# One unit behind instead of two: a pre-LN decoder layer whose weight stream runs in another order

## The chip, the cores and the metric

The kernel runs on the 8 cores of one Trainium2 chip. Each core computes one batch element, with all weights, and exchanges nothing with the others. The time of an execution is that of the slowest core, in microseconds (us) of the device. A time given for a kernel is the median of several executions.

## What is computed

Per batch element, x is 128 x 512 and the context 128 x 512, all fp32. Cut to what matters:

```python
x = x + attn(layernorm(x), w1, w2, b2, sparse_mask)      # gelu(x @ ((w1.T @ w2.T) * mask) + b2)
x = x + xattn(layernorm(x), ctx, mask, ...)
x = x + ffn(layernorm(x), weight, bias, lora...)

# xattn: 32 heads of 128, hs = its input
xn = rmsnorm(hs) * ln_weight
h_q, h_k, h_v = xn @ w_q.T, ctx @ w_k.T, ctx @ w_v.T     # each 128 x 4096
score = softmax(where(m, h_q @ h_k.T + position_bias, -inf))
out = (score @ h_v).reshape(128, 4096) @ w_out.T
return hs + out
```

The four matrices w_q, w_k, w_v and w_out are 4096 x 512 each, 8 MB apiece. In the given inputs the mask lets only some of the last 32 keys through, and the program then takes a plan for those keys alone.

## The kernel before

Sections in order: the first block's matrix and its product (until about 35 us), then the cross attention, then the last block. The cross attention is what the change touches. The plan used here, `fast`, handles four heads at a time over 32 keys; such a group is a unit, and there are 8 (0 to 7). The other plan, `full`, handles one head over 128 keys and isn't taken with these inputs. The same functions serve both.

The heads are never projected to queries. For a unit, TensorE projects the context to keys (`project`, L684, 16 matmuls, which the trace shows as 32), which are copied to `k_rows` by VectorE, transposed (`turn`, L574) and copied back to `k_turned`. The keys times the query weights give `g_ps` (`by_weights`, L719; 128 x 512). VectorE copies that to `g_rows` (L512), TensorE transposes it in four pieces (L574), ScalarE copies it to `g_turned` (L383), and the product with `q_turned` (the normed x, transposed) gives the scores (L780). VectorE adds the bias, takes the maximum and subtracts it (L529 to L533), ScalarE takes the exponential (L385), VectorE sums and scales (L535 to L540), TensorE transposes the probabilities (L760), ScalarE copies them to `prob_turned` (L380). Values are projected like keys (L684) into `v_ps`, copied to `v_rows` and `v_turned` by ScalarE, and their product with the output weights gives `vo_ps` (`by_weights`, L719), copied to `vo_rows` (L392, ScalarE; by quarters at L399 and L521). At last `vo_rows` times `prob_turned` is added up over all units in two banks (`add_unit`, L735).

The weights come in 32 chunks of 1 MB (128 x 2048 fp32), one of each kind `k`, `q`, `v`, `o` per unit. `stream_order` sets in which order they lie in memory, are loaded by SyncE into a ring of 12 slots (`RING`), and are used by TensorE. SyncE issues chunk n when the semaphore `chunk_used` says that chunk n - 12 was used; TensorE counts it up in the matmuls that follow (`frees`). The last two chunks, outputs of units 6 and 7, are loaded in quarters of 256 KB (one quarter of the output columns each, `last_in`).

TensorE's order is written out by hand. A pass u of the loop in `attention` does keys of unit u + 1, the query product and scores of unit u, and for the unit v = u - lag (lag is 2) the turning of the values and the output product; the additions in it are those of unit v - 1. Behind the loop, `last_by_weights` and `add_last` do units 6 and 7 by quarters, 8 products and 8 additions in turn. The rest of the kernel (residual, layernorm, the last product in three split parts, L647 and L656) follows.

Of the kernel before, what the change touches and what calls it, by code (L numbers as in the profile page):

```python
# [15 lines left out]
P = 128  # L29
# [10 lines left out]
def stream_order(chunks):  # L40


    order = [("k", 0)]
    for n in range(chunks + 2):
        order += [(kind, m) for kind, m in (("k", n + 1), ("q", n), ("v", n - 1), ("o", n - 2)) if 0 <= m < chunks]
    return order


def build(nc, x, keep_mask, w12, sparse_mask, b2, stream, ctx_tail, ctx_all, bias_tail, bias_all, ln_weight,
# [12 lines left out]
    fast = Plan(keys=TAIL, heads=4, per_chunk=1, units=CHUNKS, lag=2, prob_slots=3)  # L62
    full = Plan(keys=P, heads=1, per_chunk=4, units=HEADS, lag=8, prob_slots=9)

    with ExitStack() as ctx:
# [83 lines left out]
        last_in = [[sem(f"last_in{w}_{c}") for c in range(DC)] for w in range(2)]  # L149
# [74 lines left out]
        def _(sp):  # L224
# [10 lines left out]
            for n in range(len(ORDER)):  # L235
# [3 lines left out]
                if n < len(ORDER) - 2:  # L239
                    sp.dma_start(weights[:, n % RING, :], stream[n]).then_inc(weights_in[n % RING], 16)  # L240
                else:

                    for c in range(DC):
                        quarter = slice(c * D, (c + 1) * D)
                        sp.dma_start(weights[:, n % RING, quarter],
                                     stream[n][:, quarter]).then_inc(last_in[n - len(ORDER)][c], 16)
# [85 lines left out]
        def _(act):  # L332
# [32 lines left out]
            def attention(plan):  # L365
# [5 lines left out]
                for u in range(plan.units + plan.lag - 1):  # L371
# [14 lines left out]
                    n = new_chunk(plan, v + 1)  # L386
# [8 lines left out]
                n = new_chunk(plan, plan.units - 1)  # L395
                for w in range(2):
                    for c in (0, 2):
                        act.wait_ge(last_vo_done, DC * w + c + 1)
                        act.copy(vo_rows[:, cols(c)], last_vo_ps[c][:, cols(c)]).then_inc(last_vo_copied[c], 1)  # L399
                        if n is not None and (w, c) == (0, 0):  # L400
                            act.wait_ge(v_turn_done, n + 1)
                            act.copy(v_turned[:, n % 2, 0:plan.per_chunk, :].rearrange("p j t -> p (j t)"),
                                     v_ps[:, 0:width]).then_inc(v_turn_copied, 1)
# [16 lines left out]
        def _(dve):  # L420
# [70 lines left out]
            def attention(plan):  # L491
# [26 lines left out]
                for w in range(2):  # L518
                    for c in (1, 3):
                        dve.wait_ge(last_vo_done, DC * w + c + 1)  # L520
# [50 lines left out]
        def _(pe):  # L571
# [91 lines left out]
            def attention(plan):  # L663
# [77 lines left out]
                for u in range(plan.units + plan.lag - 1):  # L741
# [24 lines left out]
                    if v == 1:  # L766
                        begin_x2()
# [144 lines left out]
```

## Time and profile before

| | us |
|---|---|
| median of 3 runs | 136.63 |
| lowest and highest | 134.87, 137.12 |
| the profiled execution, its own time | 133.79 |
| its span on the slowest core | 132.0 |
| its spans on the 8 cores | 129.9 to 132.0 |
| TensorE busy in the span | 103.9 (79%) |
| VectorE, ScalarE busy | 41.9, 28.0 |
| moved by the transfer engines | 39.28 MB, 298 GB/s |

The span reaches from the first to the last instruction of a core; the execution's own time has 1.8 us more around it. Busy times are sums over one core. TensorE's clock has two levels, 1.2 and 2.4 GHz; the granted clock is shown as a share of the higher.

### The profile page before, as it was taken

How to read it: one execution, taken by the hardware profiler on the slowest of the kernel's cores; microseconds unless marked ns; L12 is line 12 of the kernel's file. 1: busy time of each engine (PE TensorE's matmuls, PEld its weight loads, DVE VectorE, ACT ScalarE, POOL GpSimd, SP SyncE). 2: the span in 40 equal slices, each digit the busy share in tenths (PEclk: the TensorE clock that was granted, in tenths of full speed). 3: DMA queues.
4: the chain of work that ended last, by engine and by line, in shares of the span. 5: the costliest groups of instructions: out<-in, count | busy, mean ns of one | idle time of the engine just before them, and what ended most of it. 6: DMA issues, size and time to landing. Idle time of an engine off the chain costs nothing.

```text
span 132.0 us, 2347 instructions; the slowest of 8 cores (129.9 to 132.0 us)
## 1 busy us (share of the span) xinstructions
PE 103.9 (79%) x978; PEld 61.7 (47%) x978; DVE 41.9 (32%) x119; ACT 28.0 (21%) x69; POOL 13.8 (10%) x30
## 2 busy tenths in 40 slices
PE   0599999999505756987888998989379928996991
PEld 0244543433204412937363965747235604763690
DVE  0400156057860102252535062533102312310252
ACT  0320100051470001012133132322101221232320
POOL 3030000006777000000000000000000000000060
PEclk9999999999996555579999999999855995999999
DMA  3986999999999999999999999999999999997002
GB/s 101 292 252 171 316 393 312 350 340 335 338 363 330 338 335 360 325 350 328 340 345 328 345 323 345 333 325 343 343 343 330 318 303 348 305 264 284 30 0 79
DMA packets 8162, 39.28 MB, mean 298 GB/s; under 512 B 1394, under 2 KB 1778, under 8 KB 4180
## 3 DMA queue, kind: packets, MB, share of 16 engines
q1 hardware_dynamic: 7440, 38.87, 88.4%
q10 hardware_dynamic: 708, 0.22, 0.9%
q8 instruction: 9, 0.15, 0.5%
q14 instruction: 5, 0.04, 0.2%
HBM read 38.82 MB, written 0.26 MB: 296 GB/s over the span
## 4 chain that ended last, share of the span: by engine, by line
PE 57%; DMA 27%; issue 7%; DVE 5%; ACT 1%; SPq 0%; DVEq 0%
DMA weights<-stream 24%; PE bank L581 12%; PE bank L684 10%; PE bank L719 10%; PE bank L574 5%; PE bank L780 5%; PE bank L735 4%; DMA w_sb<-w 3%; PE bank L600 3%; PE bank L611 3%; PE bank L606 3%; DVE g_rows L512 3%; ACT g_turned L383 1%; PE bank L595 1%; PE bank L656 1%
## 5 line engine op out<-in xcount | busy, mean ns | idle before, releaser
L684 PE MATMUL bank<-weights,ctx_tail_sb 128*32 128x128 f32 x512 | 21.1, 311 | 10.2 <-issue 7.6
L684 PEld LDWEIGHTS bank<-weights,ctx_tail_sb 128*32 128x32 f32 x512 | 16.1, 124 | 15.2 <-issue 13.3
L581 PE MATMUL bank<-w_sb 128*128 128x512 f32 x32 | 16.6, 680 | 4.6 <-DMA w_sb<-w 4.6
L719 PE MATMUL bank<-weights,k_turned 128*32 128x512 f32 x64 | 11.7, 790 | 3.0 <-DMA weights<-stream 3.0
L581 PEld LDWEIGHTS bank<-w_sb 128*128 128x128 f32 x32 | 6.9, 221 | 12.9 <-issue 8.2
L780 PE MATMUL bank<-g_turned,q_turned 128*128 128x128 f32 x64 | 9.8, 301 | 2.1 <-ACT g_turned L383 2.1
L719 PE MATMUL bank<-weights,v_turned 128*32 128x128 f32 (+1 forms) x112 | 9.7, 417 | 1.4 <-DMA weights<-stream 1.4
L735 PE MATMUL bank<-prob_turned,vo_rows 128*128 128x128 f32 x64 | 10.3, 290 | 0.0
L324 POOL TENSOR_TENSOR x_lo<-x_turned,x_hi 128x256 fp32r<-128x256 f32 x2 | 1.5, 732 | 84.1 <-ACT x_hi L416 84.1
L780 PEld LDWEIGHTS bank<-g_turned,q_turned 128*128 128x128 f32 x64 | 8.6, 208 | 3.0 <-ACT g_turned L383 1.8
L512 DVE COPY g_rows<-bank 128x512 f32<-128x512 f32 x8 | 5.5, 692 | 12.7 <-PE bank L719 12.7
L529 DVE TENSOR_TENSOR score<-bank,bias_tail_sb 128x128 f32<-128x128 f32 x8 | 2.3, 292 | 22.6 <-PE bank L780 22.6
L735 PEld LDWEIGHTS bank<-prob_turned,vo_rows 128*128 128x128 f32 x64 | 8.7, 200 | 1.4 <-issue 1.2
L574 PE MATMUL bank<-ident,g_rows 128*128 128x128 f32 x32 | 6.6, 342 | 3.3 <-DVE g_rows L512 3.3
L383 ACT COPY g_turned<-bank 128x512 f32<-128x512 f32 x8 | 4.7, 587 | 19.6 <-PE bank L574 19.6
L496 DVE COPY k_rows<-bank 128x128 f32<-128x128 f32 x8 | 2.3, 290 | 14.8 <-PE bank L684 14.8
L574 PEld LDWEIGHTS bank<-ident,g_rows 128*128 128x128 f32 x32 | 4.2, 169 | 5.5 <-DVE g_rows L512 5.5
L385 ACT ACTIVATE score<-score 128x128 f32<-128x128 f32 x8 | 2.5, 312 | 19.7 <-DVE score L533 19.7
L574 PEld LDWEIGHTS bank<-ident,k_rows 128*128 128x128 f32 x8 | 1.2, 155 | 8.8 <-DVE k_rows L496 5.5
L317 POOL TENSOR_TENSOR ffn_w_lo<-ffn_w,ffn_w_hi 128x512 fp32r<-128x512 f32 x4 | 4.9, 1265 | 1.6 <-ACT ffn_w_hi L363 1.6
L266 POOL TENSOR_TENSOR numbers<-numbers 128x1 f32<-128x1 f32 x4 | 2.2, 555 | 27.1 <-DVE numbers L431 26.7
L380 ACT COPY prob_turned<-bank 128x128 f32<-128x128 f32 x8 | 2.1, 267 | 13.5 <-PE bank L760 13.5
(103 smaller groups left out, 106.8 us busy)
## 6 DMA issues: line engine op xcount, KB each, us to landing
weights<-stream SPq DMA_DIRECT2D x30, 1024.0 KB, 23.3
w_sb<-w SPq DMA_DIRECT2D x4, 512.0 KB, 7.2
weights<-stream SPq DMA_DIRECT2D x8, 256.0 KB, 23.4
sp_mask<-sparse_mask SPq DMA_DIRECT2D x1, 1024.0 KB, 15.0
ffn_w<-ffn_weight SPq DMA_DIRECT2D x1, 1024.0 KB, 17.0
bias_tail_sb<-bias_tail SPq DMA_DIRECT2D x1, 512.0 KB, 19.3
x_rows<-x SPq DMA_DIRECT2D x1, 256.0 KB, 4.5
out<-gelu_rows SPq DMA_DIRECT2D x2, 128.0 KB, 1.8
```

The costliest lines, as they stand in the source:

```text
L317: pool.tensor_tensor(ffn_w_lo[:, c, :], ffn_w[:, c, :], f32(ffn_w_hi[:, c, :]), ALU.subtract).then_inc(ffn_w_lo_done, 1)
L383: act.copy(g_turned[:], g_turn_ps[:]).then_inc(g_turn_copied, 1)
L512: dve.tensor_copy(g_rows[:], g_ps[:]).then_inc(g_copied, 1)
L574: t = pe.transpose(dst[:, cols(c)], src[:, cols(c)], ident[:])
L581: mm = pe.matmul(mix_ps[c][:], w12_sb[:, d, 0, cols(c)], w12_sb[:, d, 1, :], start=d == 0, stop=d == DC - 1)
L600: mm = pe.matmul(y_ps[:], x_turned[:, c, :], mix[:, c, :], start=False, stop=c == DC - 1)
L606: pe.matmul(lora_ps[c][:], lora_a_sb[0:RANKS, cols(c)], lora_b_sb[0:RANKS, :], start=True, stop=True).then_inc(lora_done, 1)
L611: mm = pe.matmul(center_ps[:], mean_of[:], ffn_w[:, c, :], start=c == 0, stop=c == DC - 1)
L684: mm = pe.matmul(dst[group_rows(j), 0:P], ctx_of[:, c, :], w[:, c, j, :], start=c == 0, stop=c == DC - 1)
L719: mm = pe.matmul(dst[group_rows(j), at], rows[:, group_rows(j)], w[:, j, of_axis, :], start=True, stop=True)
L735: return pe.matmul(x2_turn_ps[c // 2][:, cols(c % 2)], vo_rows[:, cols(c)], prob_turned[:, v % plan.prob_slots, :], start=False, stop=v == ...
L780: mm = pe.matmul(s_ps[:, 0:P], q_turned[:, c, :], g_turned[:, cols(c)], start=c == 0, stop=c == DC - 1)
```

## The change

The order of the stream becomes: next keys, queries, output of the unit behind, values. Written out, before and after:

```text
before  k0 | k1 q0 | k2 q1 v0 | k3 q2 v1 o0 | ... | k7 q6 v5 o4 | q7 v6 o5 | v7 o6 | o7
after   k0 | k1 q0 v0 | k2 q1 o0 v1 | ... | k7 q6 o5 v6 | q7 o6 v7 | o7
```

With it the lag falls from 2 to 1. In a pass the order of TensorE's and ScalarE's work follows the stream: output product and additions of unit v behind the scores of unit u, then the values of unit u. Only the last output chunk is loaded and used by quarters; that of unit 6 is used whole inside the loop. The probabilities of unit 7 are turned inside the last pass. `new_chunk(plan, v + 1)` gives way to `ended_chunk(plan, u)`, which is a chunk's number when the unit is its last. The core of the diff:

```diff
-    for n in range(chunks + 2):
-        order += [(kind, m) for kind, m in (("k", n + 1), ("q", n), ("v", n - 1), ("o", n - 2)) if 0 <= m < chunks]
+    for n in range(chunks + 1):
+        order += [(kind, m) for kind, m in (("k", n + 1), ("q", n), ("o", n - 1), ("v", n)) if 0 <= m < chunks]
...
-    fast = Plan(keys=TAIL, heads=4, per_chunk=1, units=CHUNKS, lag=2, prob_slots=3)
+    fast = Plan(keys=TAIL, heads=4, per_chunk=1, units=CHUNKS, lag=1, prob_slots=2)
...
+        def ended_chunk(plan, u):
+
+            return u // plan.per_chunk if 0 <= u < plan.units and (u + 1) % plan.per_chunk == 0 else None
...
-                if n < len(ORDER) - 2:
+                if n < len(ORDER) - 1:
                     sp.dma_start(weights[:, n % RING, :], stream[n]).then_inc(weights_in[n % RING], 16)
...
-                    n = new_chunk(plan, v + 1)
+                    if 0 <= v < plan.units - 1:
+                        act.wait_ge(vo_done, v + 1)
+                        act.copy(vo_rows[:], vo_ps[:]).then_inc(vo_copied, 1)
+                    if plan is fast and u == plan.units - 1:
+                        act.wait_ge(prob_turn_done, u + 1)
+                        act.copy(prob_turned[:, u % plan.prob_slots, :], prob_turn_ps[:, 0:P]).then_inc(prob_turn_copied, 1)
+                    n = ended_chunk(plan, u)
                     if n is not None:
                         act.wait_ge(v_done, n + 1)
                         act.copy(v_rows[:, 0:width], v_ps[:, 0:width]).then_inc(v_copied, 1)
-                    if 0 <= v < plan.units - 2:
-                        act.wait_ge(vo_done, v + 1)
-                        act.copy(vo_rows[:], vo_ps[:]).then_inc(vo_copied, 1)
...
-                    m = new_chunk(plan, v + 1)
-                    if m is not None:
-                        values(m)
-                    if 0 <= v < plan.units - 2:
+                    if 0 <= v < plan.units - 1:
                         m = new_chunk(plan, v)
                         if m is not None:
                             pe.wait_ge(v_turn_copied, m + 1)
-                        if v >= 1:
-                            pe.wait_ge(vo_copied, v)
                         by_weights(vo_ps, "o", v_turned, v).then_inc(vo_done, 1)
...
+                        if v == 0:
+                            begin_x2()
+                        pe.wait_ge(prob_turn_copied, v + 1)
+                        pe.wait_ge(vo_copied, v + 1)
+                        for c in range(DC):
+                            add_unit(v, c)
+                    if plan is fast and u == plan.units - 1:
+                        turn_prob(u)
+                    m = ended_chunk(plan, u)
+                    if m is not None:
+                        values(m)
```

On TensorE, one full pass of the loop. Before, from the key projection of the next unit on (in before `turn` is L574, `project` L684, `by_weights` L719, additions L735, scores L780):

```order
306 L684 MATMUL bank<-weights,ctx_tail_sb 32x128 x16
307 L574 MATMUL bank<-ident,v_rows 128x128
308 L719 MATMUL bank<-weights,k_turned 32x512 x4
309 L574 MATMUL bank<-ident,k_rows 128x128
310 L760 MATMUL bank<-ident,score 128x128
311 L574 MATMUL bank<-ident,g_rows 128x128 x4
312 L735 MATMUL bank<-prob_turned,vo_rows 128x128 x4
313 L780 MATMUL bank<-g_turned,q_turned 128x128 x4
314 L684 MATMUL bank<-weights,ctx_tail_sb 32x128 x16
315 L719 MATMUL bank<-weights,v_turned 32x512 x4
```

After (there `turn` is L565, `project` L675, `by_weights` L710, the probabilities' turn L732, additions L726, scores L767; x32 is the projection of values and that of the next keys in one row):

```order
300 L675 MATMUL bank<-weights,ctx_tail_sb 32x128 x32
301 L565 MATMUL bank<-ident,v_rows 128x128
302 L710 MATMUL bank<-weights,k_turned 32x512 x4
303 L565 MATMUL bank<-ident,k_rows 128x128
304 L732 MATMUL bank<-ident,score 128x128
305 L565 MATMUL bank<-ident,g_rows 128x128 x4
306 L767 MATMUL bank<-g_turned,q_turned 128x128 x4
307 L710 MATMUL bank<-weights,v_turned 32x512 x4
308 L726 MATMUL bank<-prob_turned,vo_rows 128x128 x4
```

The additions moved from between the turns of g_rows and the scores to behind the output product whose copy they read.

On TensorE, the end of the attention before, from the output product of unit 5 on:

```order
323 L719 MATMUL bank<-weights,v_turned 32x512 x4
324 L574 MATMUL bank<-ident,v_rows 128x128
325 L760 MATMUL bank<-ident,score 128x128
326 L735 MATMUL bank<-prob_turned,vo_rows 128x128 x4
327 L684 MATMUL bank<-weights,ctx_tail_sb 32x128 x16
328 L719 MATMUL bank<-weights,v_turned 32x128 x8
329 L574 MATMUL bank<-ident,v_rows 128x128
330 L735 MATMUL bank<-prob_turned,vo_rows 128x128
331 L719 MATMUL bank<-weights,v_turned 32x128 x4
332 L735 MATMUL bank<-prob_turned,vo_rows 128x128
```

And after, from the last query product on:

```order
311 L710 MATMUL bank<-weights,k_turned 32x512 x4
312 L732 MATMUL bank<-ident,score 128x128
313 L565 MATMUL bank<-ident,g_rows 128x128 x4
314 L767 MATMUL bank<-g_turned,q_turned 128x128 x4
315 L710 MATMUL bank<-weights,v_turned 32x512 x4
316 L726 MATMUL bank<-prob_turned,vo_rows 128x128 x4
317 L732 MATMUL bank<-ident,score 128x128
318 L675 MATMUL bank<-weights,ctx_tail_sb 32x128 x16
319 L565 MATMUL bank<-ident,v_rows 128x128
320 L710 MATMUL bank<-weights,v_turned 32x128 x8
321 L726 MATMUL bank<-prob_turned,vo_rows 128x128
322 L710 MATMUL bank<-weights,v_turned 32x128 x4
```

The output product of unit 6 (row 315) is whole now and stands ahead of the last values' projection (318) and turn (319); four quarter products stand behind that turn instead of seven or eight.

On ScalarE, the last pass before and after. Before:

```order
203 L385 ACTIVATE score<-score 128x128
204 L389 COPY v_rows<-bank 128x128
205 L392 COPY vo_rows<-bank 128x512
206 L376 COPY v_turned<-bank 128x128
207 L380 COPY prob_turned<-bank 128x128
208 L389 COPY v_rows<-bank 128x128
209 L399 COPY vo_rows<-bank 128x128
```

After:

```order
208 L376 ACTIVATE score<-score 128x128
209 L379 COPY vo_rows<-bank 128x512
210 L382 COPY prob_turned<-bank 128x128
211 L386 COPY v_rows<-bank 128x128
212 L390 COPY v_turned<-bank 128x128
213 L395 COPY vo_rows<-bank 128x128 x2
```

The copy of vo_rows stands directly behind the exponential now, that of the last values behind both.

## Rows read from the trace of the kernel before

**Rows 1.** The page: span, and the transfer engines' busy tenths in 40 slices

```profile
span 132.0 us, 2347 instructions; the slowest of 8 cores (129.9 to 132.0 us)
...
DMA  3986999999999999999999999999999999997002
```

**Rows 2.** Windows: length, busy of PE PEld DVE ACT POOL, clock, transfer share, GB/s

```profile
123.00:123.50 0.50, 0.50 (x10) 0.20 (x9) 0.00 (x0) 0.15 (x1) 0.00 (x0) 1.00 0.14 53
123.50:124.00 0.50, 0.50 (x10) 0.36 (x10) 0.29 (x1) 0.00 (x0) 0.00 (x0) 1.00 0.00 0
```

**Rows 3.** Timeline, core 3, behind the stream's last waits: start, us, instruction, idle before

```profile
120.01 0.42 PE L719 MATMUL bank<-weights,v_turned 128*32 128x128 f32 x8 [1.20 <-DMA weights<-stream]
...
120.36 0.33 PE L574 MATMUL bank<-ident,v_rows 128*128 128x128 f32 x1
...
120.73 0.27 ACT L402 COPY v_turned<-bank 128x128 f32<-128x128 f32 x1 [1.56 <-PE bank L574]
...
124.72 0.42 PE L719 MATMUL bank<-weights,v_turned 128*32 128x128 f32 x8
```

**Rows 4.** Windows of core 3 from 88 to 120 us

```profile
88.00:95.00 7.00, 4.57 (x60) 3.31 (x61) 1.94 (x8) 1.64 (x4) 0.00 (x0) 1.00 0.99 339
95.00:102.00 7.00, 6.09 (x50) 3.39 (x51) 1.18 (x3) 0.57 (x3) 0.00 (x0) 0.51 1.01 341
...
105.90:108.30 2.40, 0.10 (x1) 0.01 (x1) 0.11 (x1) 0.67 (x2) 0.00 (x0) 1.00 0.94 294
108.30:112.00 3.70, 3.30 (x15) 1.56 (x16) 0.69 (x1) 0.31 (x2) 0.00 (x0) 0.54 1.00 346
...
116.00:120.00 4.00, 2.69 (x49) 2.14 (x49) 0.06 (x1) 1.26 (x5) 0.00 (x0) 1.00 0.92 266
```

**Rows 5.** Timeline of core 2: the output product of unit 5

```profile
114.32 1.06 PE L719 MATMUL bank<-weights,v_turned 128*32 128x512 f32 x8 [0.87 <-DMA weights<-stream]
```

**Rows 6.** Timeline of core 7: output product of unit 5, last values' projection

```profile
114.74 1.06 PE L719 MATMUL bank<-weights,v_turned 128*32 128x512 f32 x8 [1.56 <-DMA weights<-stream]
...
118.05 1.08 PE L684 MATMUL bank<-weights,ctx_tail_sb 128*32 128x128 f32 x32 [0.38 <-DMA weights<-stream]
```

**Rows 7.** Timeline of core 3: the pass of the last query chunk

```profile
108.32 1.69 PE L719 MATMUL bank<-weights,k_turned 128*32 128x512 f32 x8 [2.32 <-DMA weights<-stream]
...
110.80 1.12 PE L574 MATMUL bank<-ident,g_rows 128*128 128x128 f32 x4 [0.38 <-DVE g_rows L512]
111.71 1.22 PE L735 MATMUL bank<-prob_turned,vo_rows 128*128 128x128 f32 x8
```

**Rows 8.** Chain that ended last, core 3: start, us, engine, line

```profile
59.50 0.59 ACT g_turned L383
...
78.94 1.07 PE bank L719 x8
...
80.78 0.66 PE bank L574 x4
81.44 0.89 PE bank L735 x8
82.33 0.94 PE bank L780 x8
83.27 1.01 PE bank L684 x32
84.28 0.86 PE bank L719 x8
...
86.27 0.99 PE bank L719 x5
```

**Rows 9.** Timeline of core 3: behind the last scores, VectorE and ScalarE

```profile
113.86 0.29 DVE L529 TENSOR_TENSOR score<-bank,bias_tail_sb 128x128 f32<-128x128 f32 x1 [3.11 <-PE bank L780]
...
114.83 0.31 ACT L385 ACTIVATE score<-score 128x128 f32<-128x128 f32 x1 [2.29 <-DVE score L533]
```

**Rows 10.** Transfer issues: KB each, median us from issue to landing

```profile
weights<-stream SPq DMA_DIRECT2D x30, 1024.0 KB, 23.3
```

More of the change, by code:

```diff
@@ L148, in build @@
         weights_in = [sem(f"weights_in{i}") for i in range(RING)]
-        last_in = [[sem(f"last_in{w}_{c}") for c in range(DC)] for w in range(2)]
+        last_in = [sem(f"last_in{c}") for c in range(DC)]
         out_stored = sem("out_stored")
@@ L245, in _ @@
                         sp.dma_start(weights[:, n % RING, quarter],
-                                     stream[n][:, quarter]).then_inc(last_in[n - len(ORDER)][c], 16)
+                                     stream[n][:, quarter]).then_inc(last_in[c], 16)
                 if n == 0:
@@ L389, in attention @@
                         act.copy(v_rows[:, 0:width], v_ps[:, 0:width]).then_inc(v_copied, 1)
-                    if 0 <= v < plan.units - 2:
-                        act.wait_ge(vo_done, v + 1)
-                        act.copy(vo_rows[:], vo_ps[:]).then_inc(vo_copied, 1)
[L395 to L403, printed above, removed]
+                if plan is fast:
+                    n = plan.units - 1
+                    act.wait_ge(v_turn_done, n + 1)
+                    act.copy(v_turned[:, n % 2, 0, :], v_ps[:, 0:width]).then_inc(v_turn_copied, 1)
+                for c in (0, 2):
+                    act.wait_ge(last_vo_done, c + 1)
+                    act.copy(vo_rows[:, cols(c)], last_vo_ps[c][:, cols(c)]).then_inc(last_vo_copied[c], 1)
             general = branch(act)
@@ L516, in attention @@
                         softmax(plan, u)
-                for w in range(2):
-                    for c in (1, 3):
-                        dve.wait_ge(last_vo_done, DC * w + c + 1)
-                        dve.tensor_copy(vo_rows[:, cols(c)], last_vo_ps[c][:, cols(c)]).then_inc(last_vo_copied[c], 1)
+                for c in (1, 3):
+                    dve.wait_ge(last_vo_done, c + 1)
+                    dve.tensor_copy(vo_rows[:, cols(c)], last_vo_ps[c][:, cols(c)]).then_inc(last_vo_copied[c], 1)
             def softmax(plan, u):
@@ L808, in attention, with last_by_weights, add_last @@
+                def last_by_weights(c):
+                    by_weights(last_vo_ps[c], "o", v_turned, plan.units - 1, c).then_inc(last_vo_done, 1)
+                def add_last(c):
+                    pe.wait_ge(last_vo_copied[c], 1)
+                    return add_unit(plan.units - 1, c)
+                if plan is fast:
+                    turn_values(plan.units - 1)
                 pe.wait_ge(g_turn_copied, plan.units)
                 pe.wait_ge(prob_turn_copied, plan.units)
-                m = new_chunk(plan, plan.units - 1)
@@ L833, in attention @@
+                last_by_weights(3)
+                add_last(2)
                 pe.wait_ge(ffn_w_lo_done, DC)
@@ L835, in attention @@
                 forward(0, 0, (hi_hi,))
-                add_last(1, 3).then_inc(x2_turn_done, 1)
+                add_last(3).then_inc(x2_turn_done, 1)
             general = branch(pe)
```

54 lines of the change are left out of this document (13 added, 41 removed).

## The prediction

> **What bounds the kernel now.** I read the page's slices first. The transfer engines are at nine tenths or more from the fifth of 40 slices to the 36th, 7 tenths in the next, and then stop [rows 1]. So for most of the span the stream of 32 weight chunks sets the pace, and nothing that a compute engine saves in the middle can show. That leaves the two ends of the stream to look at: whether it can run dry, and what happens once it has ended.
>
> The windows at the end give the second: the transfer engines are busy at a share of 0.14 from 123.0 to 123.5 us and at 0.00 from then on [rows 2]. TensorE last waits for the stream at 120.01 (second quarter of the output chunk of unit 6). Behind that it works without a gap through the seven quarter products and their additions, and the last quarter product, of unit 7, starts at 124.72 [rows 3]. So that product starts some 1.2 us after the last bytes. It is TensorE's work on two output chunks that is late there, not the data. From 124.72 to the end of the span are 7.3 us (132.0 less 124.72), which the change leaves as they are.
>
> **The part that is to gain.** Of the two output chunks at the end only one is left, so four quarter products and four additions go from behind the stream's end. If nothing else held TensorE, the last quarter product could start as its data land, between 123.5 and 124.0 [rows 2]; I take 123.8, as the notice of a landing comes behind its bytes. That would be 124.72 less 123.8, 0.9 us saved. It is the bound from below, unless the stream itself ends earlier: four of eight quarter transfers become one of full size. In the window from 116 to 120 in which the quarters came, the rate was 266 GB/s at a share of 0.92, against 339 at 0.99 from 88 to 95 [rows 4]. What 4 us lack at that rate is 0.29 MB, or 0.9 us at 339 GB/s. Half of it, 0.4 us, might come back with half of the quarters, all of it at most: a gain of 1.3 us, or 1.8.
>
> **The part that costs.** The order of the stream moves the last query chunk two places back: before it is 27th of 32 (behind it came the values of unit 6, an output, the last values and two outputs), after it is 29th, followed by one output, the last values and the last output. Where a core waited for the 29th and the 30th chunk the trace has their landing: core 2 had the 29th at 114.32, core 7 at 114.74 and the 30th at 118.05, so 3.3 us a chunk [rows 5, 6]. On core 3 the 27th was waited for until 108.32 [rows 7]; 6.6 us later is 114.9. I take 114.6, in the middle of 114.3 and 114.9.
>
> From that landing on the changed program is one chain, since a unit's output product now follows in the same pass, one unit behind instead of two. I add it up with rows at the full clock [rows 8]:
> - query product 1.07 (as 78.94 to 80.01), copy of g_rows with its hand-overs 0.76 (80.01 to 80.78), four turns 0.66, copy of g_turned 0.59 and 0.06, scores 0.94, and 0.1 until their last result is there (110.80 and 1.12 against 111.71 shows such an overlap [rows 7]): 4.2, ends at 118.8.
> - the output product of unit 6 runs behind the scores and ends 0.86 later. Its copy, however, stands behind the exponential in ScalarE's queue. In the trace the exponential starts 0.97 us after VectorE's first step on the scores (113.86 to 114.83) and takes 0.31 [rows 9], so it ends 1.3 us after the scores, at 120.1; then the copy, of the shape of g_turned's, 0.59: 120.8. TensorE waits about 1.0 us for it. Before, other work stood there.
> - additions of unit 6, 0.89; turn of the last probabilities, 0.3 (the form at 120.36 [rows 3]); projection of the last values, 1.01: 122.95. The last values (31st chunk, two behind) have landed by 114.9 + 6.6 = 121.5, so they don't hold this.
> - copy of v_rows 0.3, turn and copy of v_turned 0.64 (120.36 to 121.00 [rows 3]), hand-over: the first quarter product of unit 7 starts at about 123.95.
> - from there, in the new order, first to last quarter product: two products at once (2 x 0.36), then addition, product, addition, 0.42 + 0.36 + 0.42: 1.9 to 2.0. The last quarter product starts at 125.9.
>
> Against 124.72 that is 1.2 us later, not earlier. With the landing at 114.3 and 0.2 less for hand-overs it is 0.7; with 114.9 and a little more for them 1.6. The wait that was the last one, for TensorE's queue of quarter products, is replaced by the chain from the last query chunk.
>
> **The clock.** A chain of this kind leaves TensorE idle in pieces. In the trace the granted clock fell to 0.5 behind the stretches in which TensorE waited: 0.10 us busy in the 2.4 us from 105.9, then 0.54 of the clock until 112.0; before that 4.57 of 7.0 us busy from 88 to 95, with two empty microseconds at its end, then 0.51 until 102 [rows 4].  After the change TensorE waits for the values of unit 6 to be turned and then for the last query chunk with nothing to fill in (about 1.0 to 1.5 us), and again at each copy of the chain. In the 11.4 us from 114.6 to 126 the products above add up to some 7.5 us, a share of 0.66, close to the 4.57 of 7.0. Not every core will fall to 1.2 GHz there, but the time is that of the slowest of eight. The price is read from the pass of the last query chunk in the trace, which had such a stretch: product 1.69 against 1.07, turns 1.12 against 0.66, additions 1.22 against 1.06 [rows 7, 8], together 1.2 us. I take one such stretch, 1.2 us, on the slowest core; bounds are 0 and three of them.
>
> The Trainium skill's page "TensorE: Matmul & The Clock Gate", section "HAM oscillation — how this bites in real kernels", describes a kernel in which each wait for a transfer throttles the array, so that the next tile starts cold. The trace agrees with it at 95 and at 108 us [rows 4]; by that rule the last pass would be cold on most cores, which is my forecast and the slow rival below.
>
> **Whether the stream can run dry.** SyncE issues chunk n once chunk n - 12 is free, and a full-size chunk takes 23.3 us from issue to landing in the median [rows 10], seven chunks' time, so seven are in flight. The new pass is longer while TensorE is behind the stream (in the chain until the product at 86.27): it was 7.3 us a pass (78.94 to 86.27 [rows 8]), and gets the wait for the copy (1.0) and, at the copy of g_turned, loses the additions that covered it (0.6): 8.9 us, for four chunks that take 13.2 us to arrive. TensorE so catches up one to two passes later, but chunks are freed in time. I cost it at nothing; if the cover were gone, each microsecond of it would be one of the total. The removed semaphores and four issues of SyncE's lie beside transfers: nothing.
>
> **The sum.** The profiled execution took 133.79 us, of which 132.0 are span. 133.79 + 1.2 + 1.2 = 136.2. The median of the runs shown is 136.63, 2.8 us above that execution, and they spread from 134.87 to 137.12; the same 2.4 us on the median give 139.0. A measurement of this kernel can tell about 2% (2.7 us) from no change.
>
> **Rivals.**
> 1. No low stretch in the last pass: the chain alone, 0.7 to 1.6 us, about 137.9. For it: the products at 114.32, 114.74 and 118.05 took 1.06 to 1.08, all at the full clock [rows 5, 6]. Against: dense work stood ahead of those.
> 2. Clearly slower. The clock stays at 1.2 GHz through the last pass, up to the first quarter products of unit 7, as it did from 95 to 102 (0.51 [rows 4]). Then scores (0.94), output product (0.86), additions (0.89) and projection (1.01) are up to twice as long, as 1.2 is half of 2.4 GHz: 3.7 us more, of which the exponential hides the output product's 0.86. That is 1.2 + 1.2 + 2.8 = 5.2 at the most; I take 4.0, as the dense product-and-projection stretches bring the clock back: 140.6. It decides when the stretch begins before the last scores and lasts through the output product.
> 3. Faster. The last quarter's landing, not the chain, sets the end. It would need the last query chunk 2 us earlier than read, or the copy of vo_rows not behind the exponential. Gain 0.9, with an earlier end of the stream up to 1.8: 135.3. The DMA page of the skill ("DMA: Bandwidth & Descriptors", section "Rules for kernel authors") prefers transfers of at least 1 MiB; one more of them here speaks for this rival.
> 4. The change does nothing that shows, because the slowest core's end comes from something else: the spans of the eight cores lie between 129.9 and 132.0 [rows 1], so this is inside the range.
>
> **How the numbers follow.** Forecast 0.40 (138.2 to 139.9), rival 1 with 4 together 0.24, rival 2 0.24, rival 3 0.12. Over 2% slower are rival 2 and a third of the forecast's range: 0.38. Over 2% faster is the far end of rival 3: 0.04. Within 2%: 0.58. The range leaves out half of rival 3 and the top of rival 2: 135.3 to 141.3.
>
> **What would show it.** In the changed profile the last query product should start at 114 to 115 us, TensorE should wait about 1 us for the copy of vo_rows in each pass, the first quarter product of unit 7 should wait for the copy of v_turned and not for the stream, and the last should start 1 us or more later than 124.72. If it waits for the stream instead, the chain is wrong and rival 3 is right. If the clock is 1.00 on all cores from 112 us on, the second term is wrong. If the transfer share dips before 110 us, the stream ran dry and all of this is too low.

## The result: 139.24 us, against 135.77 before

| | before | changed |
|---|---|---|
| median of 10 runs, us | 135.77 | 139.24 |
| lowest and highest | 134.2, 138.66 | 136.84, 150.12 |
| ratio, 95% interval | | 1.0227 [1.0142, 1.0312] |

The change makes the kernel slower by some 2.3%; the interval reaches to both sides of 2%. Ratios and intervals, here and below, compare only fast executions (none that is over 1.5% above the fastest of its kernel, or has one half of the chip behind the other), while the medians take in all; the profiled execution of the changed kernel (140.01 us) is a slow one, so rows of a second profile, of a fast one, stand beside it. So differences are read from the ratios: 2.27% of 135.77 us are 3.1 us, where the medians differ by 3.5. The second profile is of the same kernel on another chip (139.1 us on its slowest core). The profile before was itself 2 us below the median of its kernel.

In the first profile the spans of the cores lie far apart, 130.9 to 138.2, where before they lay within 2.1 us. That is the first thing to see: the slowest core has something that the others have less of.

The page of the changed kernel, the slices that answer to [rows 1], with the granted clock and TensorE's busy share above:

```profile
span 138.2 us, 2291 instructions; the slowest of 8 cores (130.9 to 138.2 us)
...
PE   0699999999027879698878696796745797776791
...
PEclk9999999999975777999999999999996555999999
DMA  3996999999999999999999999999999999810002
```

A slice is 3.5 us here, 3.3 before. The stream still runs without a gap: nine tenths until the 34th slice, 8 in the 35th (which ends at 120.9 us), 1 in the 36th. TensorE is busy at 6 to 7 tenths from slice 34 to 38, and the clock is at half in the four slices ahead of the stream's end, from 104 to 117.5 us.

The end of the stream in windows of the slowest core (columns as in [rows 2], to which they answer):

```profile
121.00:122.00 1.00, 0.65 (x4) 0.41 (x4) 0.00 (x0) 0.31 (x1) 0.00 (x0) 1.00 0.43 158
...
123.00:123.50 0.50, 0.50 (x9) 0.38 (x11) 0.00 (x0) 0.00 (x0) 0.00 (x0) 1.00 0.06 25
...
124.00:124.50 0.50, 0.48 (x8) 0.00 (x0) 0.43 (x2) 0.00 (x1) 0.00 (x0) 1.00 0.00 0
```

The last bytes come by 124 us, as before, 7 us ahead of this core's last quarter product at 130.95.

TensorE's timeline on core 0, whose clock stayed at 1.00 here, and which answers to [rows 3] and [rows 7]:

```profile
102.71 1.07 PE L710 MATMUL bank<-weights,k_turned 128*32 128x512 f32 x8 [1.85 <-DMA weights<-stream]
...
111.85 1.06 PE L710 MATMUL bank<-weights,k_turned 128*32 128x512 f32 x8
...
113.73 0.66 PE L565 MATMUL bank<-ident,g_rows 128*128 128x128 f32 x4 [0.55 <-DVE g_rows L504]
115.06 1.16 PE L767 MATMUL bank<-g_turned,q_turned 128*128 128x128 f32 x8 [0.68 <-ACT g_turned L374]
116.15 1.07 PE L710 MATMUL bank<-weights,v_turned 128*32 128x512 f32 x8
118.16 1.13 PE L726 MATMUL bank<-prob_turned,vo_rows 128*128 128x128 f32 x8 [0.94 <-ACT vo_rows L379]
...
119.33 1.08 PE L675 MATMUL bank<-weights,ctx_tail_sb 128*32 128x128 f32 x32
120.80 0.33 PE L565 MATMUL bank<-ident,v_rows 128*128 128x128 f32 x1 [0.39 <-ACT v_rows L386]
121.68 0.64 PE L710 MATMUL bank<-weights,v_turned 128*32 128x128 f32 x16 [0.56 <-ACT v_turned L390]
...
123.69 0.43 PE L710 MATMUL bank<-weights,v_turned 128*32 128x128 f32 x8
```

Every wait from 111.85 on is for a copy, none for the stream. The last pass is the chain that was forecast: 9.83 us from the last query product to the first quarter product, and 2.01 more to the last one. These numbers are the same to 0.02 us on all eight cores. Core 0 got its weights early in this execution, so its chain ended early too. On core 3, the slowest:

```profile
102.66 1.08 PE L675 MATMUL bank<-weights,ctx_tail_sb 128*32 128x128 f32 x32 [1.86 <-DMA weights<-stream]
...
105.47 1.93 PE L710 MATMUL bank<-weights,k_turned 128*32 128x512 f32 x8 [1.47 <-DMA weights<-stream]
...
110.00 2.08 PE L767 MATMUL bank<-g_turned,q_turned 128*128 128x128 f32 x8 [0.68 <-ACT g_turned L374]
112.01 1.94 PE L710 MATMUL bank<-weights,v_turned 128*32 128x512 f32 x8
114.74 2.04 PE L726 MATMUL bank<-prob_turned,vo_rows 128*128 128x128 f32 x8 [0.80 <-ACT vo_rows L379]
...
119.09 1.06 PE L710 MATMUL bank<-weights,k_turned 128*32 128x512 f32 x8
...
128.94 0.65 PE L710 MATMUL bank<-weights,v_turned 128*32 128x128 f32 x16 [0.56 <-ACT v_turned L390]
```

The last pass itself is again 9.85 us (119.09 to 128.94). But the pass before it, from the query product of unit 6 at 105.47, took 13.6 us instead of 9.1 on core 0 (102.71 to 111.85): most products in it take nearly twice as long. TensorE came to the last query product late and didn't wait for its chunk. When that chunk lands shows where a core waited for both query chunks, as core 1 did:

```profile
103.41 1.08 PE L675 MATMUL bank<-weights,ctx_tail_sb 128*32 128x128 f32 x32 [1.21 <-DMA weights<-stream]
...
106.48 1.06 PE L710 MATMUL bank<-weights,k_turned 128*32 128x512 f32 x8 [1.73 <-DMA weights<-stream]
...
116.09 1.06 PE L710 MATMUL bank<-weights,k_turned 128*32 128x512 f32 x8 [0.46 <-DMA weights<-stream]
```

From one to the other are 9.6 us, for three chunks (the output of unit 5, the values of unit 6, the last query chunk; there are no further keys). A pass at the full clock takes 9.1 of them, so it has half a microsecond of room, and the 13.6 us of core 3 overrun it by some 4 us (an estimate, 13.6 less 9.6). The windows of the same core show why (answer to [rows 4]):

```profile
98.00:102.00 4.00, 2.14 (x40) 1.78 (x40) 0.82 (x3) 0.78 (x3) 0.00 (x0) 1.00 1.00 332
102.00:105.40 3.40, 1.34 (x33) 0.98 (x33) 0.29 (x1) 0.27 (x1) 0.00 (x0) 0.86 1.02 325
105.40:112.00 6.60, 5.66 (x22) 3.01 (x22) 0.89 (x2) 0.85 (x2) 0.00 (x0) 0.50 0.99 340
112.00:118.00 6.00, 5.20 (x41) 3.17 (x44) 1.69 (x6) 0.90 (x2) 0.00 (x0) 0.50 0.99 305
```

The stream's two waits at 102.66 and 105.47 left TensorE busy 3.48 of 7.4 us; from 105.4 on it had 1.2 GHz until 118.

The second profile shows the same on its slowest core, with a shorter low stretch: the pass of unit 6 took 11.2 us there (108.78 to 119.96).

```profile
108.78 1.06 PE L710 MATMUL bank<-weights,k_turned 128*32 128x512 f32 x8 [1.95 <-DMA weights<-stream]
...
112.44 2.07 PE L767 MATMUL bank<-g_turned,q_turned 128*128 128x128 f32 x8 [0.67 <-ACT g_turned L374]
...
119.96 1.06 PE L710 MATMUL bank<-weights,k_turned 128*32 128x512 f32 x8
...
129.81 0.65 PE L710 MATMUL bank<-weights,v_turned 128*32 128x128 f32 x16 [0.56 <-ACT v_turned L390]
```

So two costs stand there: a chain of fixed length in the last pass, and the clock, here in the pass before. The experiments take them apart.

### The profile page after: what moved, and what is told of

It reads as the page before. It is cut to its first block, busy times and chain, and to the rows that moved or that the text cites. A ratio compares the mean times of both kernels' runs of the same rounds, so it can differ in the third digit from the quotient of the medians.

```text
span 138.2 us, 2291 instructions; the slowest of 8 cores (130.9 to 138.2 us)
## 1 busy us (share of the span) xinstructions
PE 104.5 (76%) x954; PEld 60.9 (44%) x954; DVE 41.3 (30%) x117; ACT 28.3 (20%) x68; POOL 13.8 (10%) x30
## 4 chain that ended last, share of the span: by engine, by line
PE 57%; DMA 23%; DVE 6%; issue 6%; ACT 5%; DVEq 0%
DMA weights<-stream 20%; PE bank L572 12%; PE bank L675 10%; PE bank L710 8%; PE bank L767 6%; PE bank L565 5%; PE bank L726 5%; DVE g_rows L504 3%; DMA w_sb<-w 3%; PE bank L591 3%; PE bank L602 3%; PE bank L597 3%; ACT g_turned L374 3%; ACT vo_rows L379 1%; PE bank L722 1%
## 5 line engine op out<-in xcount | busy, mean ns | idle before, releaser
L675 PE MATMUL bank<-weights,ctx_tail_sb 128*32 128x128 f32 x512 | 19.7, 312 | 8.1 <-issue 5.9
L675 PEld LDWEIGHTS bank<-weights,ctx_tail_sb 128*32 128x32 f32 x512 | 16.0, 126 | 10.4 <-issue 8.8
L767 PE MATMUL bank<-g_turned,q_turned 128*128 128x128 f32 x64 | 10.9, 319 | 5.5 <-ACT g_turned L374 5.5
L726 PE MATMUL bank<-prob_turned,vo_rows 128*128 128x128 f32 x64 | 10.7, 307 | 5.7 <-ACT vo_rows L379 5.5
L726 PEld LDWEIGHTS bank<-prob_turned,vo_rows 128*128 128x128 f32 x64 | 8.8, 208 | 12.4 <-issue 12.0
L767 PEld LDWEIGHTS bank<-g_turned,q_turned 128*128 128x128 f32 x64 | 9.1, 217 | 7.7 <-ACT g_turned L374 6.6
L710 PE MATMUL bank<-weights,k_turned 128*32 128x512 f32 x64 | 9.9, 695 | 1.5 <-DMA weights<-stream 1.5
L710 PE MATMUL bank<-weights,v_turned 128*32 128x512 f32 (+1 forms) x88 | 9.8, 528 | 0.6 <-ACT v_turned L390 0.6
L565 PE MATMUL bank<-ident,g_rows 128*128 128x128 f32 x32 | 5.7, 305 | 3.7 <-DVE g_rows L504 3.7
L565 PEld LDWEIGHTS bank<-ident,g_rows 128*128 128x128 f32 x32 | 3.6, 150 | 5.7 <-DVE g_rows L504 5.7
L386 ACT COPY v_rows<-bank 128x128 f32<-128x128 f32 x8 | 2.1, 266 | 17.0 <-PE bank L675 17.0
L565 PEld LDWEIGHTS bank<-ident,k_rows 128*128 128x128 f32 x8 | 1.2, 151 | 8.0 <-DVE k_rows L488 6.3
```

The source lines that it names most:

```text
L565: t = pe.transpose(dst[:, cols(c)], src[:, cols(c)], ident[:])
L675: mm = pe.matmul(dst[group_rows(j), 0:P], ctx_of[:, c, :], w[:, c, j, :], start=c == 0, stop=c == DC - 1)
L710: mm = pe.matmul(dst[group_rows(j), at], rows[:, group_rows(j)], w[:, j, of_axis, :], start=True, stop=True)
L726: return pe.matmul(x2_turn_ps[c // 2][:, cols(c % 2)], vo_rows[:, cols(c)], prob_turned[:, v % plan.prob_slots, :], start=False, stop=v == ...
L767: mm = pe.matmul(s_ps[:, 0:P], q_turned[:, c, :], g_turned[:, cols(c)], start=c == 0, stop=c == DC - 1)
```

## Experiments

Twelve runs were made in three groups, each group on one chip beside runs of the kernel before. Ratios are to that kernel's runs of the same group, with the 95% interval; 1% is some 1.4 us. The changed kernel alone gave 1.0227, 1.0338 and 1.0214 in the first measurement and in two groups, so only differences within a group are read closely. The third group has no run of it.

### First group: what the clock costs

**The changed kernel again.** 

> The changed kernel itself, unchanged, as the yardstick of this group of kernels on one chip. Both theories expect 1.01 to 1.03 of the kernel before. The theory of chain and clock (the pass behind the last query chunk is one chain that ends after the stream, and on the slowest core a stretch at 1.2 GHz in the last two passes comes on top) expects the slowest core to be one with such a stretch between 100 and 126 us in most profiles, and the first quarter product of the last unit to wait for the copy of v_turned on every core.

Measured: 141.99 us against 137.98, ratio 1.0338 [1.0263, 1.0414]. A little above what was expected. The first quarter product waits for the copy of v_turned on all cores. The slowest core of this profile, core 0 with 139.3 us, was at the low clock from 99 to 110 us, but has the full clock from its query product of unit 6 on and then waits for the last query chunk; what ends last there is a late landing and the chain:

```profile
120.27 1.06 PE L710 MATMUL bank<-weights,k_turned 128*32 128x512 f32 x8 [0.41 <-DMA weights<-stream]
```

Core 3 (139.1 us) shows the stretch that was forecast, in the last pass itself, which takes 13.65 us there:

```profile
116.23 1.06 PE L710 MATMUL bank<-weights,k_turned 128*32 128x512 f32 x8 [0.80 <-DMA weights<-stream]
...
119.90 2.08 PE L767 MATMUL bank<-g_turned,q_turned 128*128 128x128 f32 x8 [0.68 <-ACT g_turned L374]
...
129.88 0.64 PE L710 MATMUL bank<-weights,v_turned 128*32 128x128 f32 x16 [0.56 <-ACT v_turned L390]
```

Over the three profiles of the changed kernel, 11 of 24 cores have a low stretch in the pass of unit 6, and this one alone has it in the last pass.

**TensorE kept busy through the waits for the stream.** The fillers' results are thrown away.

```diff
+                def fill(k):
+                    for _ in range(k):
+                        pe.matmul(g_ps[:], ident[:], x_rows[:], start=True, stop=True)
...
+                    if plan is fast:
+                        fill({6: 2, 7: 1}.get(u, 0))      # at the head of pass u
...
+                    if plan is fast:
+                        fill({6: 1}.get(u, 0))            # ahead of the query product
```

> The changed kernel with TensorE kept busy where it waits for the stream: two products of 128 x 128 by 128 x 512 into a free bank ahead of the last key projection, one ahead of the query product of unit 6, one ahead of that of unit 7 (about 0.86 us each at 2.4 GHz). Their results are not used. Theory of chain and clock: the granted clock stays at 1.00 from 100 us on on nearly all cores, the slow stretches of the slowest core go, and the ratio to before falls from about 1.022 to about 1.010, the 1.2 us of the chain. Rival, chain alone (the low stretches lie in waits and cost nothing): no gain, and 0 to 0.5 us lost where the fillers are in the way, ratio 1.02 to 1.03.

Measured: 139.64 us, ratio 1.0191 [1.0111, 1.0272], 1.5% or 2.0 us less than the changed kernel beside it (2.35 us by the medians). The fillers (L736) stand in the waits, and the clock stays at 1.00 on all eight cores from 84 us on; timeline and windows of the slowest, core 6:

```profile
103.50 1.98 PE L736 MATMUL bank<-x_rows,ident 128*128 128x512 f32 x4
105.42 1.08 PE L675 MATMUL bank<-weights,ctx_tail_sb 128*32 128x128 f32 x32
...
108.23 1.06 PE L710 MATMUL bank<-weights,k_turned 128*32 128x512 f32 x8 [0.61 <-DMA weights<-stream]
...
118.59 1.06 PE L710 MATMUL bank<-weights,k_turned 128*32 128x512 f32 x8 [0.76 <-DMA weights<-stream]
```

```profile
100.00:106.00 6.00, 5.06 (x75) 3.05 (x70) 1.25 (x5) 1.05 (x3) 0.00 (x0) 1.00 1.00 329
106.00:112.00 6.00, 4.27 (x42) 1.96 (x33) 1.18 (x3) 1.12 (x3) 0.00 (x0) 1.00 1.00 341
112.00:118.00 6.00, 4.90 (x57) 2.78 (x55) 1.69 (x6) 1.17 (x4) 0.00 (x0) 1.00 1.01 328
```

The last query product waits for its chunk again (0.76), which is how a pass without a low stretch looks. Behind that product the chain takes its 9.83 and 2.00 us, as before. Adding work has made the kernel faster; the rival, that low stretches lie in waits and cost nothing, predicted a loss and is out. It didn't come down to the 1.010 that I expected: 1.9% or 2.6 us remain (the interval is 1.5 to 3.7 us), with no low stretch left to blame.

**The same fillers in the kernel before.** 

> Control: the kernel before with the same fillers, two ahead of the last key projection and two ahead of the query product of unit 7. Theory of chain and clock: there a low stretch has 6 us of slack until the last product, so nothing changes, 0.99 to 1.005. Rival (the clock sets the end of both kernels): as much gain as in the changed kernel, 0.985 to 0.99.

Measured: 137.77 against 137.98, ratio 0.9971 [0.9918, 1.0024]. No change that can be told, as expected. The control isn't quite even: none of the four fillers stands ahead of the query product of unit 6, and six of eight cores of its profile still have low stretches. That a slow pass is caught up with a lag of two shows more plainly in [rows 4] and [rows 7]: core 3 was at half the clock from 95 to 102 us and still waited 2.32 us for the last query chunk.

**The copy of vo_rows ahead of the exponential.** 

> The changed kernel with ScalarE's copy of vo_rows ahead of the exponential instead of behind it, in every pass. In the profile after, TensorE waits 0.94 us for this copy in each pass, the last too. Theory of chain: the wait falls to 0.6 us or so, each pass and the last one are 0.3 to 0.4 us shorter, the exponential is later by up to 0.6 but not waited for; the time falls by 0.3 to 0.4 us, ratio to the changed kernel 0.997. Rival (the last query chunk's chain is not what ends last; the stream is): no change at all, and the first quarter products wait for the stream.

Measured: 141.90 against 141.99 for the changed kernel, ratios 1.0238 [1.0150, 1.0327] and 1.0338 [1.0263, 1.0414]. The medians show nothing, the ratios 1% with intervals that overlap, so the time neither shows nor rules out the 0.3 to 0.4 us. The wait that was to fall to 0.6 settles more. Its timeline on core 3 (last query product at 118.35):

```profile
122.67 1.07 PE L713 MATMUL bank<-weights,v_turned 128*32 128x512 f32 x8
...
123.81 0.59 ACT L377 COPY vo_rows<-bank 128x512 f32<-128x512 f32 x1 [2.27 <-PE bank L713]
124.29 0.31 ACT L379 ACTIVATE score<-score 128x128 f32<-128x128 f32 x1
124.54 1.13 PE L729 MATMUL bank<-prob_turned,vo_rows 128*128 128x128 f32 x8 [0.80 <-ACT vo_rows L377]
```

The copy starts 1.14 us behind the product's start even with a free ScalarE, that is 0.07 us behind the product's end, and TensorE still waits 0.80 instead of 0.94. So the exponential had only 0.14 us of the 0.94; the rest is the copy itself (0.59) with 0.07 us ahead of it and 0.14 behind. And the 0.14 us won are lost to the probabilities, which are later: the last pass is 9.84 us long, as before. In the step that was to bring the gain the expectation failed.

### Second group: what the chain costs

**Values projection ahead of the additions.** So that it fills the wait for the copy.

```diff
                         if v == 0:
                             begin_x2()
+                        if plan is fast:
+                            values(u)
+                            if u == plan.units - 1:
+                                turn_prob(u)
                         pe.wait_ge(prob_turn_copied, v + 1)
```

> The changed kernel with each unit's values projection ahead of the additions of the unit behind (in the last pass also the turn of the last probabilities), so that the projection fills the 0.94 us in which TensorE waits for the copy of vo_rows. Theory of chain: in the last pass the wait of 0.94 and the one for v_rows (0.39) go, the first quarter product of the last unit starts 1.0 to 1.3 us earlier behind the last query product (8.6 us instead of 9.85) as long as the last values have landed; ratio to the changed kernel 0.992, if the clock is no worse. Rival (the landing of the last values, 31st of 32, is as late as the copies): 0 to 0.3 us, and the values projection waits for the stream on most cores. The clock could take it back: TensorE has more room ahead of the stream.

Measured: 138.97 us against 141.85 for the changed kernel in this group, ratios 1.0048 [0.9981, 1.0116] and 1.0214 [1.0141, 1.0287]. That is 1.7% or 2.3 us, about twice what was expected of the last pass alone (2.9 us by the medians). That pass is 8.6 to 8.9 us now instead of 9.85. The rest comes, most likely, from the passes before, which the same edit shortens, so that TensorE has more room to reach the last query product in time: it waits for that chunk on four of eight cores, against one in the profile of the changed kernel in this group (two and four in its other profiles, so this sign is weak). On core 4:

```profile
116.71 1.07 PE L710 MATMUL bank<-weights,k_turned 128*32 128x512 f32 x8 [0.71 <-DMA weights<-stream]
...
122.33 1.08 PE L675 MATMUL bank<-weights,ctx_tail_sb 128*32 128x128 f32 x32 [0.26 <-DMA weights<-stream]
...
125.30 0.64 PE L710 MATMUL bank<-weights,v_turned 128*32 128x128 f32 x16 [0.59 <-ACT v_turned L390]
```

**Both together.** 

> Values projection ahead of the additions and the fillers of the second kernel together. If clock and chain are two separate costs, the two gains add up: 2.0 to 2.4 us for the clock and 0.5 to 1.2 for the chain, ratio to the kernel before 1.005 to 1.015 against 1.02 to 1.03 of the changed kernel. If they are one cost, no better than the better of both.

Measured: 138.33 us, ratio 1.0007 [0.9947, 1.0067], better than the expected 1.005 to 1.015. By the ratios that is 2.9 us below the changed kernel, less than 2.0 and 2.3 added. The two costs would overlap if a shorter pass and a full clock both bring TensorE to the last query product in time; the first gain is of another chip, so this isn't shown. On four cores the pass of unit 6 is down to 8.4 to 8.7 us, against 9.6 with the fillers alone. What was lost by the change is back, but nothing is won over the kernel before.

**The output chunk of unit 6 in four transfers.** 

> The changed kernel with the output chunk of unit 6 loaded in four transfers of 256 KB again, still waited for and used whole. Theory: the size of the transfers moves the stream's end by 0 to 0.5 us and the end hangs on the chain, so 0 to 0.3 us slower, not to be told from the changed kernel. Rival (the stream's rate with small transfers, 266 against 339 GB/s, is what one saves by the change): the stream ends up to 0.9 us later and so does the kernel.

Measured: 142.24 against 141.85, ratios 1.0346 [1.0281, 1.0411] and 1.0214 [1.0141, 1.0287]. The medians differ by 0.4 us, the ratios by 1.3% with intervals that just touch, and the changed kernel by itself differs by as much between groups; by the times the theories can't be told apart. The traces speak against the rival: the transfer engines are at half or more until 122.0 to 124.0 us here and until 122.3 to 124.0 in the changed kernel beside it, so the stream doesn't end later. The three slowest cores have a low stretch in the pass of unit 6 (11.2 to 12.8 us).

**The changed kernel a third time.** 

> The changed kernel as yardstick of this group on its chip: 1.02 to 1.035 of the kernel before.

Measured: 141.85 us, ratio 1.0214 [1.0141, 1.0287].

### Third group: single parts

**Fillers in the last pass only.** 

> The changed kernel with two fillers (1.7 us at 2.4 GHz) ahead of the query product of unit 7 only, none in the pass before. Theory: the low stretches begin with the waits before the last key projection and the query product of unit 6, so they stay, the last query product is later by up to 1.7 us less what it waited, and the kernel is 1.0 to 1.7 us slower than the changed one, ratio 1.03 to 1.045. Rival (what counts is the clock inside the last pass, the term as I predicted it): a gain as with the first fillers, ratio 1.01 to 1.02.

```diff
-                        fill({6: 2, 7: 1}.get(u, 0))
+                        fill({7: 2}.get(u, 0))
```

Measured: 142.06 us, ratio 1.0346 [1.0276, 1.0417], within the expected range. No gain; as slow as the changed kernel was in the first group, or slower. The fillers themselves cost part of that: the pass of unit 6 with them takes 10.4 us at the full clock instead of 9.1. The slowest core has the low stretch where the fillers don't reach:

```profile
107.20 1.94 PE L710 MATMUL bank<-weights,k_turned 128*32 128x512 f32 x8 [2.45 <-DMA weights<-stream]
...
120.26 1.99 PE L736 MATMUL bank<-x_rows,ident 128*128 128x512 f32 x4
122.08 0.27 PE L565 MATMUL bank<-ident,v_rows 128*128 128x128 f32 x1
122.29 1.06 PE L710 MATMUL bank<-weights,k_turned 128*32 128x512 f32 x8
```

With the second kernel this places most of the clock's cost: it arises from the waits ahead of pass 6, not inside the last pass, where I had put it.

**The last query chunk two places later, in the kernel before.**

```diff
+    last = order.index(("q", chunks - 1))
+    order[last:last + 3] = order[last + 1:last + 3] + [order[last]]
```

> The kernel before with one change to the stream alone: the last query chunk is 29th instead of 27th, behind the values of unit 6 and the output of unit 5, as it lies in the changed kernel. TensorE's order stays that of before. Theory of chain: scores, additions, values of units 6 and 7 then wait behind the query product until 114.6; the last pass is some 10.1 us from that product to the first quarter of unit 6, in which the waits for data go, 8.5 to 9.5 us; seven more quarter steps of 0.775 follow. The last quarter product is 3 to 5 us later than in before, ratio 1.02 to 1.035. Rival (the place of the query chunk is harmless, the lag of one costs): ratio 0.995 to 1.01.

Measured: 144.45 us against 137.96, ratio 1.0549 [1.0459, 1.0639]; 6.5 us by the medians and 7.5 by the ratio, more than the 3 to 5 that were expected. Its slowest core:

```profile
116.55 1.93 PE L721 MATMUL bank<-weights,k_turned 128*32 128x512 f32 x8 [8.29 <-DMA weights<-stream]
...
121.91 1.91 PE L782 MATMUL bank<-g_turned,q_turned 128*128 128x128 f32 x8
```

TensorE stands 8.29 us before that product with values and outputs behind it whose data have landed, and then does the start of the pass at half the clock (12.3 us to the first quarter product instead of the expected 10.1). The place of the last query chunk is dear by itself, which is the first premise of the chain. What I had left out is the clock behind so long a wait.

**The output chunk of unit 6 in one transfer, in the kernel before.**

```diff
-                if n < len(ORDER) - 2:
+                if n < len(ORDER) - 1:
```

> The kernel before with the output chunk of unit 6 loaded in one transfer, used in quarters as before: the change of load size alone. Theory: the first quarter product of unit 6 waits until the whole chunk has landed, 120.5 to 121.3 instead of 118.4, and seven quarter steps of 0.775 us behind it put the last one at 126 to 126.7, 1.3 to 2.0 us later than 124.72: ratio 1.01 to 1.015. Rival (small transfers cost the stream): the stream ends earlier by 0.4 to 0.9 us, which takes half of that back, 1.003 to 1.008.

Measured: 141.56 us, ratio 1.0177 [1.0051, 1.0302]. Slower as expected; the interval is wide and holds the expected 1.01 to 1.015 and most of the rival's 1.003 to 1.008. On seven of eight cores the first quarter product waits for the whole chunk; on core 0:

```profile
122.43 0.64 PE L719 MATMUL bank<-weights,v_turned 128*32 128x128 f32 x16 [2.16 <-DMA weights<-stream]
```

So the quarters of the unit before the last earn their place as long as its work is left for the end.

**The turn of the last values ahead of the additions too.** 

> The kernel with values projection ahead of the additions and fillers, and now the turn of the last values also ahead of the additions of unit 6, so that the additions cover ScalarE's copies of v_rows and v_turned. In its profile the additions start at 124.48 and the first quarter product waits 0.71 us for the copy of v_turned. Theory: this wait goes, 0.4 to 0.5 us less in the last pass, ratio to before 0.995 to 1.000, the best that this order of the stream gives, since the last values land as 31st of 32. Rival: the last quarter waits for the stream by now, no gain.

Measured: 139.06 us, ratio 1.0145 [1.007, 1.0221]. The expected 0.995 to 1.000 is missed; but it ran on another chip than the kernel that it was to improve on, so the two can't be compared to a per cent. Its last pass is 8.7 us on seven of eight cores, where that kernel has 8.6 to 9.7: TensorE now waits for the probabilities (0.43) and for v_rows (0.52) instead of for v_turned. Whether it is a little better or worse than the other stays open.

## Why the prediction held, and where it didn't

**The time and the range held.** 139.0 us were forecast and 139.24 measured, range 135.3 to 141.3. That the two are so close is partly luck. The sum was made on the median of three runs (136.63), which ten runs put at 135.77; it lacked about 1 us of difference: 2.4 forecast, 3.5 measured by the medians (139.24 less 135.77) and 3.1 by the ratio. The likeliest class was "within 2%" at 0.58; the measured ratio lies just beyond, with an interval that reaches back to 1.4%.

**What bounds the kernel: held.** The stream fills the time until its last bytes at about 123.5 us in the first profiles of both kernels, and only what is behind its end, or delays it, counts. It never ran dry. From the last quarter product to the end are 7.3 us in both, as forecast.

**The gain that was looked for: held that it doesn't come.** The last quarter product never waits for the stream in the changed kernel, on any core of its profiles.

**The chain: mechanism held, 0.5 us too short.** I summed 9.35 us from the last query product to the first quarter product (114.6 to 123.95) and 1.95 to the last one; measured are 9.83 and 2.01. Of the missing half microsecond 0.34 stands in the last values' projection, copies and turn, which took 2.35 us (119.33 to 121.68 on core 0) where I had summed 2.0; TensorE waits there 0.39 for v_rows and 0.56 for v_turned. With the fillers, where the clock is out of the way, the kernel is 2.6 us (1.5 to 3.7) slower than before, next to a predicted 1.2 plus these 0.5; the difference lies inside the interval and isn't explained further.

One link of the chain had the wrong cause. I put the wait for the copy of vo_rows (1.0 us predicted, 0.94 measured) down to the exponential ahead of it. With the copy first the wait is still 0.80: TensorE has nothing else to do in the 0.59 us of the copy and 0.21 us around it. The exponential is worth 0.14.

**Where the chain starts: half right.** I started it at the landing of the last query chunk, at 114 to 115 us, and had TensorE wait 1.0 to 1.5 us for it. In the first profile that product starts at 111.85 to 119.09, in the two others at 116.2 to 120.3, so the landing differs by several microseconds between cores and executions. Only 7 of 24 cores wait for the chunk, 0.80 us at most. I had treated the last pass as alone, when it is the last of two: from the query product of unit 6 on, a pass takes 9.1 us at the full clock, against 9.6 us until the last query chunk lands on core 1. That room is half a microsecond, and a slow pass (13.6 us on core 3) overruns it by some 4 us.

**The clock: mechanism held, place mostly wrong, size too small.** I forecast one low stretch in the last pass on the slowest core, 1.2 us. The price was read from a pass that was at the low clock for its first 3.5 us or so. The low stretches come mostly in the pass of unit 6, after the waits ahead of it, and keeping the clock up is worth 2.0 us (the fillers' gain). In the last pass there was one, on a core within 0.2 us of the slowest of its execution; it made the pass 3.8 us longer, where the second rival had 4.0 at most for the clock (1.2 and 2.8). The Trainium skill's page "TensorE: Matmul & The Clock Gate", section "HAM oscillation — how this bites in real kernels", describes waits for transfers behind which the next tile of work starts at the low clock. Core 3 of the first profile agrees with it (waits of 1.86 and 1.47 us, then half the clock until 118 us); core 1 doesn't (waits of 1.21 and 1.73 us, clock 1.00).

**The transfer size: not settled.** A gain of 0.4 us, at most 0.9, was allowed for it. The kernel made to show it is slower by 0.4 us in the medians and 1.3% in the ratios, which can't be told from how the changed kernel varies, and its stream ends no later.

## What to carry to other kernels

When a stream of data sets the pace, sort its last chunks by the length of the work behind each: the one with the longest chain of small steps must come early, and a lag of one pass more pays for itself at the end. Ask of every wait what the clock does behind it: a slow pass costs nothing while there is room until the next chunk, and all of it once the room is gone. Count the chunks of that very pass for it: the last pass had three to wait for, those in the middle four. To see whether the clock costs anything, fill the wait with work that is thrown away; if the granted clock stays up and the kernel gets faster, it does.

## What the runs showed of the hardware beyond what was expected

- Two waits of 1.86 and 1.47 us for transfers, 3.48 busy of 7.4 us, were followed by 12 us at 1.2 GHz on core 3, while waits of 1.21 and 1.73 us on core 1 left the clock at 1.00. Of the 7.3 us by which core 3 ends later than core 0 in that execution, 4.5 are the slow pass (13.6 against 9.1 us) and 2.8 the later landing of the query chunk of unit 6 (105.47 against 102.71).
- A product of 128 x 512 (four matmuls), 1.07 us long, was copied from 1.14 us behind its start on, and the product that needs the copy started 0.73 us after the copy's start (123.81 to 124.54): TensorE stood for 0.80 us over a copy of 0.59.
- Throwing in four products of some 0.96 us each (two take 1.92 us, from 103.50 to 105.42) made the kernel 2.0 us faster.
